# Cross-attention scores on 32-row quadrants of TensorE, with narrower block-diagonal keys

**Profile.** One profiled execution on the slowest core, in us unless ns is written; L12 is line 12 of the kernel. 1 busy time (PEld: TensorE's weight loads), 2 busy tenths in 40 slices (PEclk: granted clock), 3 DMA queues, 4 the chain that ended last, 5 costly groups with the idle time before them and its releaser, 6 DMA issues. The chain is left out here.

```text
span 2148.3 us, 34798 instructions
## 1 busy us (share of the span) xinstructions
PE 1968.9 (92%) x11274; PEld 1370.3 (64%) x11275; DVE 1267.8 (59%) x2375; ACT 999.6 (47%) x2063; POOL 388.1 (18%) x585
## 2 busy tenths in 40 slices
PE   6999999999999999999999998999999832999997
PEld 5766766666666666666666665666777621667665
DVE  5666666666666665666665664666667630455553
ACT  4656656655655655665565664243333310112211
POOL 0000010000010000001000000343434334233332
PEclk9999999999999999999999999999999966999999
DMA  7112121211221211211221111121111045401110
GB/s 228 43 38 62 48 56 45 60 41 37 68 61 37 68 41 37 68 46 51 57 53 37 47 51 69 49 81 68 50 49 49 1 185 211 129 28 34 33 32 17
DMA packets 84235, 132.49 MB, mean 62 GB/s; under 512 B 7592, under 2 KB 51959, under 8 KB 83928
## 3 DMA queue, kind: packets, MB, share of 16 engines
q1 hardware_dynamic: 78616, 112.79, 18.0%
q0 software_dynamic: 5280, 13.80, 2.0%
q10 hardware_dynamic: 288, 5.24, 0.6%
HBM read 67.68 MB, written 31.49 MB: 46 GB/s over the span
## 5 line engine op out<-in xcount | busy, mean ns | idle before, releaser
L399 ACT ACTIVATE prob<-S,nmax 128x640 f32<-128x640 f32 (+7 forms) x512 | 378.8, 740 | 271.4 <-DVE nmax L469 267.5
L469 DVE TENSOR_REDUCE nmax<-S 128x1 f32<-128x640 f32 (+7 forms) x512 | 383.6, 754 | 130.0 <-PE S L310 122.9
L322 PE MATMUL TP<-ident,prob 128*128 128x128 f32 x2304 | 343.6, 276 | 0.9 <-ACT x2r L408 0.7
L308 PE MATMUL S<-k,qs 128*128 128x512 f32 (+2 forms) x768 | 307.1, 400 | 34.6 <-ACT prob L399 31.2
L308 PEld LDWEIGHTS S<-k,qs 128*128 128x128 f32 x768 | 144.8, 189 | 184.4 <-ACT prob L399 91.2
L309 PE MATMUL S<-k,qs 128*128 128x512 f32 (+2 forms) x768 | 261.1, 348 | 0.0
L322 PEld LDWEIGHTS TP<-ident,prob 128*128 128x128 f32 x2304 | 247.3, 142 | 7.4 <-ACT prob L399 0.9
L218 POOL CAST wh<-wraw 128x256 fp32r<-128x256 f32 x62 | 26.1, 421 | 1113.8 <-DMA wraw<-in_attn_W_qkv 1113.8
L352 PE MATMUL OP<-x2r,v 128*64 128x512 f32 (+3 forms) x1024 | 220.0, 531 | 0.0
L408 ACT ACTIVATE x2r<-TP 128x512 f32<-128x512 f32 x256 | 152.6, 596 | 144.2 <-PE TP L322 144.2
L454 DVE SCALAR_TENSOR_TENSOR k<-PR,k 64x512 fp32r<-64x512 f32 x126 | 86.8, 689 | 139.2 <-ACT k L393 137.2
(11 more groups left out here) (177 smaller groups left out, 2878.5 us busy)
## 6 DMA issues: line engine op xcount, KB each, us to landing
k<-k SPq DMA_DIRECT2D x128, 256.0 KB, 4.3
attention_t<-ob SPq DMA_DIRECT2D x64, 256.0 KB, 2.0
ot<-attention_t SPq DMA_DIRECT2D x8, 2048.0 KB, 8.3
w<-in_ffn_W SPq DMA_DIRECT2D x16, 1024.0 KB, 9.9
wraw<-in_attn_W_qkv SPq DMA_DIRECT2D x64, 192.0 KB, 4.2
sorted_rows<-zero SPq DMA_DIRECT2D x1, 5148.0 KB, 19.4
x2r<-sorted_rows POOLq DMA_DIRECT2D x39, 132.0 KB, 2.4
xf<-in_xT SPq DMA_DIRECT2D x8, 512.0 KB, 3.8
```

Of the source, the lines that this page charges most:

```text
L308: pe.matmul(S[s % 2][:, cols], q, k2[:, par, h, cols], start=True, stop=False)
L322: mm = pe.transpose(TP[bank][:, (j - j0) * P:(j - j0 + 1) * P], prob[:, s % 4, j * P:(j + 1) * P], ident[:, :])
L399: act.activation(prob[:, s % 4, 0:(t + 1) * P], S[s % 2][:, 0:(t + 1) * P], ACT.Exp, bias=nmax[:, s % 2:s % 2 + 1], accum_out=sums[:, par, ...
L469: dve.tensor_reduce(nmax[:, s % 2:s % 2 + 1], S[s % 2][:, 0:(t + 1) * P], AX.X, ALU.max, negate=True).then_inc(max_ready, 1)
```

**Old kernel.**

| What | Before |
| --- | --- |
| Time, median of 3 runs | 2150.03 us (2149.97 to 2151.24) |
| Span of the profiled execution | 2148.3 us |
| TensorE busy, share of the span | 1968.9 us, 92% |
| VectorE busy | 1267.8 us, 59% |
| A group in the middle (1553.00 to 1600.70 us): TensorE, VectorE, GpSimd busy | 45.53, 31.57, 20.16 us of 47.70 |
| The same stretch: granted TensorE clock | 1.00 of full speed |
| Last stretch of the groups (1700 to 1745 us): TensorE busy, clock | 34.36 us of 45.00, 0.87 |

**Reference program.**

```python
def _L0_xattn_ref(x_q, x_kv, W_q, b_q, W_k, b_k, W_v, b_v, W_out, b_out):
    q = x_q @ W_q.T + b_q          # 256 wide
    k = x_kv @ W_k.T + b_k         # 77 rows per batch
    v = x_kv @ W_v.T + b_v
    q, k, v = (_heads(q), _heads(k), _heads(v))      # 16 heads of 16
    scores = jnp.einsum('bhqd,bhkd->bhqk', q, k) / jnp.sqrt(jnp.float32(d_head))
    attn = jax.nn.softmax(scores, axis=-1)
    x = jnp.einsum('bhqk,bhkd->bhqd', attn, v)
    ...
    return x @ W_out.T + b_out
```

**Patch.** Each 32-row quadrant of the query tile holds two heads. The kernel after makes one matmul for each quadrant and half (kt) of the model width: 32 rows of weights, 154 columns of moving keys, the four quadrants of one half to four different banks, eight matmuls for a tile where there were four. The keys need only a mask for the even and the odd head of a quadrant, built once, so that they are 154 columns for each half in place of 616. A bank now holds heads in another order, which `attend` undoes with `place`.

```diff
--- before.py
+++ after.py
@@ -576,10 +576,12 @@
         ot, xin = g_in["ot"], g_in["xin"]
         ident = sb("ident2", [P, P])
         hmask = sb("hmask", [P, 8])
-        kbd_all = sb("kbd_all", [P, B, KT, 8 * SC])
+        evenodd = sb("evenodd", [P, 2])
+
+        kbd_all = sb("kbd_all", [P, B, KT, 2 * SC])
         vx_all = sb("vx_all", [SC, B, H, 32])
 
-        kbd = sb("kbd", [P, KT, 8 * SC])
+        kbd = sb("kbd", [P, KT, 2 * SC])
         vx = sb("vx", [SC, H, 32])
         r = sb("r", [P, 2, DM])
         st = sb("st", [P, 6])
@@ -605,6 +607,7 @@
         T = [ctx.enter_context(nc.psum_tensor(f"T{i}", [P, 512], F32)) for i in range(2)]
 
         consts = sem("g_consts")
+        eo_ready = sem("g_eo_ready")
         kv_psum = sem("g_kv_psum")
         kv_sb = sem("g_kv_sb")
         kv_all = sem("g_kv_all")
@@ -801,12 +804,16 @@
                     before_g = None if isinstance(g, int) and g == 0 else g - 1
                     for bank, before in (use(before_g, "q0"), use(before_g, "q1")):
                         pe.wait_ge(m_free[bank], before + 1)
-                for c in range(4):
-                    if not (isinstance(g, int) and g == 0 and a == 0):
-                        pe.wait_ge(sc_free, 16 * g + 4 * a + c - 3)
-                    pe.matmul(SP[c][:, 0:HC * SC], qT[:, c // 2, a * P:(a + 1) * P],
-                              kbd[:, c // 2, (c % 2) * HC * SC:(c % 2 + 1) * HC * SC],
-                              start=True, stop=True).then_inc(sc_ready, 1)
+                for kt in range(KT):
+
+                    for c in range(4):
+                        if kt == 0 and not (isinstance(g, int) and g == 0 and a == 0):
+                            pe.wait_ge(sc_free, 16 * g + 4 * a + c - 3)
+                        rows = slice(32 * c, 32 * c + 32)
+                        mm = pe.matmul(SP[c][:, kt * 2 * SC:(kt + 1) * 2 * SC], qT[rows, kt, a * P:(a + 1) * P],
+                                       kbd[rows, kt, :], start=True, stop=True)
+                        if kt == KT - 1:
+                            mm.then_inc(sc_ready, 1)
 
             def x_transposes(g, a):
                 pe.wait_ge(p_ready, 4 * g + a + 1)
@@ -863,7 +870,9 @@
                 for j in range(2):
                     for i in range(4):
                         h = 8 * hg + 2 * i + j
-                        mm = pe.matmul(m[32 * i:32 * i + 32, :], vx[:, h, :], pT[:, h, :],
+
+                        place = 4 * i + 2 * hg + j
+                        mm = pe.matmul(m[32 * i:32 * i + 32, :], vx[:, h, :], pT[:, place, :],
                                        start=(j == 0), stop=(j == 1))
                 mm.then_inc(ready, 1)
 
@@ -1021,12 +1030,15 @@
         def _(dve):
             step = Steps()
             dve.wait_ge(consts, 8)
+            dve.tensor_reduce(evenodd[:, :], hmask[:, :].rearrange("p (r i) -> p i r", i=2), AX.X,
+                              ALU.add).then_inc(eo_ready, 1)
+            dve.wait_ge(eo_ready, 1)
             for kt in range(KT):
                 dve.wait_ge(kv_sb, kt + 1)
                 for b in range(B):
                     dve.tensor_tensor(kbd_all[:, b, kt].rearrange("p (h j) -> p h j", j=SC),
-                                      kT[:, kt, b * SC:(b + 1) * SC].unsqueeze(1).to_broadcast([P, 8, SC]),
-                                      hmask[:, :].unsqueeze(2).to_broadcast([P, 8, SC]), ALU.mult).then_inc(kv_all, 1)
+                                      kT[:, kt, b * SC:(b + 1) * SC].unsqueeze(1).to_broadcast([P, 2, SC]),
+                                      evenodd[:, :].unsqueeze(2).to_broadcast([P, 2, SC]), ALU.mult).then_inc(kv_all, 1)
             for b in range(B):
                 dve.wait_ge(kv_psum, KT + b + 1)
                 for j in range(2):
```

**Effect.** The edit hardly moved the run time (+0.41%).

| | Before | After |
| --- | --- | --- |
| Time, median of 15 runs each | 2151.24 us | 2159.32 us |
| Ratio to before | 1 | 1.0041 (95% interval 1.0032 to 1.0050) |
| Span of the profiled execution | 2148.3 us | 2155.7 us |
| TensorE busy in it | 1968.9 us | 1959.3 us |
| One tile's scores on TensorE, without a wait between them | 2.24 us | 0.81 us |

The kernel is slower by 0.4%, though its TensorE is busy for 9.6 us less. A group's length is taken from the first tile's scores of one group to those of the next: (1695.80 - 1411.30) / 6 before, (1703.17 - 1411.48) / 6 after.

The account below looks back on a forecast made before the run. TensorE looked like the bound in the eight cross-attention groups (45.53 of 47.70 us in a middle one). Six middle groups 3 us, the first about 2, the last about 1: sum 6 us, to 2144 us, between 2136 and 2155.

Parts of the forecast that it names:

- the quadrants run side by side: Scores in the cross-attention groups: if row quadrants overlap as the attend matmuls do, a tile falls from 2.32 to about 0.6 us.
- VectorE hides most of it: Middle groups: VectorE runs without gaps during the scores and frees T0 with the logits, so only about 0.5 us is gained.
- shed time behind VectorE costs nothing: Middle groups: of 0.3 to 1.7 us shed a tile most does not reach the end; six groups give 3 us.
- the strongest way to the other side: Idle TensorE ahead of the transposes drops the clock: 2 to 3 us in each of six groups, 2160 us; slower 0.21.
- The rival that the quadrants or their order of banks are the main cost: From the experiments: small matmuls and a tile needing all four banks at once cost the time; no chance given.
- The first group, 2 us forecast: First cross-attention group: it has no logits and TensorE leads there, so a gain of about 2 us.
- The last group, 1 us forecast: Last cross-attention group: scores partly at half clock, 3.75 us for a tile, so a gain of about 1 us.

**Why the prediction was wrong.**

The prediction was a gain of 6 us, to 2144 us; the kernel became 0.41% slower, 2159.32 us. **The main cause is TensorE's clock.** The row quadrants cut a tile's scores from 2.24 to 0.81 us, but VectorE sets the pace of that part of a group, so the shed time became TensorE idle time at two places in each middle group: 1.2 to 1.5 us before the second tile's scores, which wait for VectorE to free the PSUM banks, and 0.9 to 2.2 us before the first transposes of the probabilities, which wait for VectorE to read the logits. In five of six middle groups the granted clock fell to half there, for about 37 us in all, against none before, and projections and transposes there ran at half speed. Before, the waits at the first place were at most 0.40 us, and the transposes never waited for the logits. Through the projections this reached VectorE too: it waited 5.8 us for them in the six groups, and not at all before. With idle-filling matmuls at both places in those groups the clock stayed full, and the time came back to 0.9997 of before (0.9987 to 1.0007), though TensorE then did some 3.4 us more work in each of them.

- **That the quadrants run side by side, about 0.6 us a tile: right.** 0.81 us, with sixteen weight loads in 0.58 us. The Trainium skill, "TensorEngine Tiling (Array Packing)", section "Key Properties", says that tiles can load weights and multiply in parallel; the trace agrees.
- **That VectorE hides most of it: right.** Maxima and differences of a tile take 1.62 and 1.63 us after the change, 1.63 and 1.64 us before it. The Trainium skill, "TensorEngine Tiling (Array Packing)", section "PSUM Bottleneck", says that tiling speeds up TensorE but not the reading of PSUM; the trace agrees. The one middle group at full clock was 46.4 us long in place of 47.4 us, a gain of 1.0 us; with both idle times filled the six gained 0.6 us on average. The forecast was 0.5 us.
- **The step that failed: that shed time behind VectorE costs nothing.** The sum credited each middle group with 0.5 us and let the rest of the freed time vanish without a price. The clock was named only as the strongest way to the other side, at 2 to 3 us a group and 2160 us, and put in the chance of 0.21 for slower. That was the outcome: the five groups that lost their clock were 2.2 to 3.7 us longer than the one that kept it, and the six together were 7.2 us longer than before. The forecast saw the idle time ahead of the transposes, but not the one before the second tile's scores, where about half of the half-clock time began (20 of 37 us). That its 2160 us for this case lies so near the measured time is in part luck: it had one place in each of six groups pay, and two places in five groups paid.
- **The rival that the quadrants or their order of banks are the main cost falls.** The kernel before, with no quadrants but each score matmul cut to a quarter of its columns, lost its clock at the same two places and took 1.0019 of before (1.0009 to 1.0028). With the quadrants in place and the idle times filled, the loss was gone. A middle group without quadrants was 0.6 us shorter than one with them at a like clock, and whether the order of banks costs this stays open.
- **The first group, 2 us forecast: 0.9 us.** Up to the first transposes of the probabilities it was ahead by 2.1 us (16.64 us after its first scores in place of 18.72), although TensorE now waited 0.58 us for the input of the next group's projection. Then the third tile's transposes waited 1.39 us for GpSimd's products, 0.55 us before, and about half of the gain was gone. With the idle times of the middle groups filled, the wait for the input was 3.14 us.
- **The last group, 1 us forecast: the other sign.** It has no projections to fill TensorE, ran at 0.75 of the clock where it had 0.84 before, and took 55.4 us in place of 54.8.

The account closes by the trace, from the start to the first matmul of the routing: +1.1 us ahead of the first group, -0.9 in it, +7.2 in the six middle ones, +0.6 in the last, 8.0 us in all; that matmul starts at 1758.56 us in place of 1750.55. Of the 1.1 us ahead of the first group 1.0 us is there before the first instruction that the change touches (the keys' projection starts at 1336.43 in place of 1335.41, behind the same self-attention), so no step of the prediction accounts for it; with the idle times of the middle groups filled that start came at 1334.84.

The Trainium skill, "TensorE: Matmul & The Clock Gate", section "What's actually happening", says that "the default state is throttled, and activity releases the throttle". The trace agrees in both directions: the clock fell within an idle time or up to 2.3 us behind it, and returned while TensorE worked on.

**What to carry to other kernels.**

Before making TensorE work cheaper, ask which engine ends the waits in that stretch; where it is another, the gain turns into TensorE idle time, and that time has a price when the granted clock falls: here 2.2 to 3.7 us a group, more than the 1.0 us gained at full clock. Look for every place where the freed time will pool, since filling one of two brought back 0.25 us a group and filling both 1.8 us. Read the granted clock stage by stage in the kernel after: a mean of 0.964 against 0.975 over the span hides five groups at 0.90 to 0.93.

**What was not expected of the hardware.**

- Idle times of only 0.9 to 1.5 us were followed by half clock, and not always: the second tile's scores waited 1.24 us in one group and 1.34 us in another without a fall, and 1.30 us in a third with one; the first transposes waited 1.68 us in one group without a fall and 0.87 us in another with one. Idle time of such length made a fall possible here, not certain.
- The clock did not always fall in the idle time itself: six of the eight falls in the middle groups came 0.2 to 2.3 us after TensorE had started to work again.
- Added work made the kernel faster: seven matmuls on unused data in each middle group took about 3.4 us of TensorE time and shortened the group from 48.62 to 46.85 us.
